# An audio tower in one kernel: first feed-forward results scattered in token order, second attention with folded weights and the shared expert inside its batch steps, last sum with eight buffers

### What is the reference?

```python
h = h + L0_attn(layernorm(h))
# first feed-forward: each token goes through one of 8 experts
idx = argmax(softmax(xf @ Wg + bg)); y = gelu(xf @ W1[idx] + b1) @ W2[idx] + b2
h = h + y
# second attention: one head, linear, with a decay per query token
q, k, v = x @ Wq.T, x @ Wk.T, x @ Wv.T            # x = layernorm(h)
weights = exp(log(sigmoid(x @ Wd.T + bd) + 1e-8) * clip(s - t - 1, 0)) * (s > t)
h = h + (((q @ k.T) / sqrt(256) * weights) @ v) @ Wo.T * out_scale
# second feed-forward: 4 of 32 experts for each token, and one shared expert
h = h + routed(layernorm(h)) + (silu(x @ Wg_shared) * (x @ Wu_shared)) @ Wd_shared
```

### Which lines change?

In the first feed-forward each row in `xs` gets a 257th number, the row that it has in token order. VectorE reads it from the loaded tile (`destination`), and GpSimd scatters the tile's results into `ys` in token order with one indirect DMA; a row whose number is 0 (filling) is sent out of bounds and not written. The copy of the chosen expert's first weights (`select`) moves from GpSimd to VectorE, and a tile's load now also waits until `destination` has read the buffer. The second attention reads `ys` with plain DMAs from the sync queue.

In the second attention the matrices Wk, Wq and Wv, Wo are multiplied once ahead of the steps, so that a step has two projections in place of four, and the decay logit is a 257th column of one of them. The shared expert's three products, its Silu, its product and its addition move from the loop behind into the steps, and the output's base rows are stored from there. The join holds all eight chunks in place of four. The core of the diff (the removed loop of the shared expert, declarations and the removed fetch on GpSimd are cut):

```diff
+XW = D + 1
+YROWS = 1 + B * N
...
+                dve.tensor_scalar(xn[:, slot, :, D], xn[:, slot, :, D], float(SLOTS * N), None, ALU.add)
                 dve.wait_ge(ln_pow, b + 1)
                 for it in range(2):
-                    e = dve.tensor_scalar(xn[:, slot, it, :], h[:, bass.ds(b * (2 * D) + D * it, D)], mv[:, it, 0:1],
+                    e = dve.tensor_scalar(xn[:, slot, it, 0:D], h[:, bass.ds(b * (2 * D) + D * it, D)], mv[:, it, 0:1],
                                           rstd[:, it:it + 1], ALU.subtract, ALU.mult)
...
             def load(s, r, i):
                 if i is not None:
                     sp.wait_ge(xgt_full, s - RING + 1)
+                    sp.wait_ge(ydest_set, s - RING + 1)
                 first = sp.value_load(tab[0:1, bass.ds(s + TILES0, 1)], min_val=0, max_val=E0 * XROWS - 128)
                 sp.dma_start(xg[:, r, :], xs[bass.ds(first, 128), :]).then_inc(x_in[r], 16)
...
+            def select(s, r):
+                if not (isinstance(s, int) and s < RING):
+                    dve.wait_ge(a_full, s - RING + 1)
+                e = expert(s)
+                dve.tensor_copy(w1s[:, r, :], w1[:, bass.ds(e * (DC * D), DC * D)]).then_inc(w1_set, 1)
+
+            def destination(s, r, i):
+                dve.wait_ge(x_in[r], 16 * i + 16)
                 dve.wait_ge(y_out[r], 16 * i)
+                dve.tensor_scalar(spare[:, r:r + 1], xg[:, r, D:XW], 0.0, float(2 * YROWS), ALU.is_equal,
+                                  ALU.mult).then_inc(spare_set, 1)
+                dve.wait_ge(spare_set, s + 1)
+                dve.tensor_tensor(ydest[:, r:r + 1], spare[:, r:r + 1], xg[:, r, D:XW], ALU.add).then_inc(ydest_set, 1)
+
+            def bias2(s, r, par, e):
                 dve.wait_ge(y_full, s + 1)
                 dve.tensor_tensor(yo[:, r, :], pB[par][:, 0:D], b2[:, bass.ds(e * D, D)], ALU.add).then_inc(y_set, 1)
+
+            for r in range(RING):
+                select(r, r)
 
             def steps(i):
                 for n in range(ROUND):
                     s = ROUND * i + n
                     if isinstance(s, int) and s == TILES0:
                         return
-                    bias2(s, n % RING, n % 2, (ROUND // RING) * i + n // RING, expert(s))
+                    destination(s, n % RING, (ROUND // RING) * i + n // RING)
+                    bias2(s, n % RING, n % 2, expert(s))
+                    if not (isinstance(s, int) and s + RING >= TILES0):
+                        select(s + RING, n % RING)
...
+            def scatter(s, r):
+                pool.wait_ge(y_set, s + 1)
+                wait_for(pool, y_ready, s)
+                pool.tensor_tensor(scrap[0:1, 4:5], scrap[0:1, 2:3], scrap[0:1, 3:4], ALU.add).then_inc(y_ready, 1)
+                pool.indirect_dma_start(ys[:, :], bass.IndirectOffsetOnAxis(ap=ydest[:, r:r + 1], axis=0),
+                                        yo[:, r, :], None, bounds_check=YROWS - 1, oob_is_err=False).then_inc(y_out[r], 16)
...
+            def fetch(b, par):
+                sp.dma_start(yg[:, par, :, :], rows_of(ys, b, 1)).then_inc(y_in[par], 16)
...
+            for half in range(DC):
+                for c in range(DC):
+                    mm = pe.matmul(psc[:, D * half:D * half + D], wraw[:, 1, c, 128 * half:128 * half + 128],
+                                   wraw[:, 0, c, :], start=(c == 0), stop=(c == DC - 1))
+            mm.then_inc(turned, 1)
+            pe.wait_ge(turned_out, 2)
+            for half in range(DC):
+                for c in range(DC):
+                    mm = pe.matmul(po[:, D * half:D * half + D], wraw[:, 2, c, 128 * half:128 * half + 128],
+                                   woT[:, c, :], start=(c == 0), stop=(c == DC - 1))
...
             def step(s):
                 k = s.k
                 if s.now:
                     pe.wait_ge(s_out, k + 1)
                     pe.wait_ge(v_out, k + 1)
...
+                    wait_for(pe, o_added, k)
+                    pe.matmul(po[0:HT, 0:D], sc[:, 0:HT], v[:, 0, :], start=True, stop=False)
+                    pe.matmul(po[0:HT, 0:D], sc[:, HT:2 * HT], v[:, 1, :], start=False, stop=True)
+                    pe.matmul(po[0:HT, D:2 * D], sc[:, 2 * HT:3 * HT], v[:, 1, :], start=True,
+                              stop=True).then_inc(o_full, 1)
+                if s.past:
+                    pe.wait_ge(norm4, k)
+                    if s.next:
+                        pe.wait_ge(t3_out, k + 2)
+                    else:
+                        pe.wait_ge(t4_out, k - 1)
+                    turn(t4_full, xr[:, 1 - s.par, :, 0:D])
                 if s.next:
                     pe.wait_ge(t3_out, k + 2)
-                    wait_for(pe, k_out, k + 1)
+                    wait_for(pe, v_out, k + 1)
                     for it in range(2):
                         for c in range(DC):
...
+                            mm = pe.matmul(pv[0:HT, it, 0:D + 1], xT[:, c, HT * it:HT * it + HT], wvo[:, c, :],
+                                           start=(c == 0), stop=(c == DC - 1))
+                    mm.then_inc(v_full, 1)
+                    wait_for(pe, sh_added, k - 1)
+                    for half in range(DC):
                         for c in range(DC):
-                            mm = pe.matmul(po[0:HT, D * it:D * it + D], rT[:, c, HT * it:HT * it + HT], wT[:, 3, c, :],
-                                           start=(c == 0), stop=(c == DC - 1))
-                    mm.then_inc(o_full, 1)
+                            mm = pe.matmul(pG[:, N * half:N * half + N], wqk[:, c, 128 * half:128 * half + 128],
+                                           xT[:, c, :], start=(c == 0), stop=(c == DC - 1))
+                    mm.then_inc(g_full, 1)
                 if s.past:
                     pe.wait_ge(t4_out, k)
                     pe.wait_ge(run_set, k)
...
                             mm = pe.matmul(psm[0:HT, E * it:E * it + E], xTr[:, c, HT * it:HT * it + HT], gT[:, c, :],
                                            start=(c == 0), stop=(c == DC - 1))
                     mm.then_inc(l_full, 1)
+                    wait_for(pe, sa_set, k - 1)
+                    for n in range(2):
+                        for c in range(DC):
+                            mm = pe.matmul(pgu[:, N * n:N * n + N], swg[:, c, I1 * n:I1 * n + I1], xTr[:, c, :],
+                                           start=(c == 0), stop=(c == DC - 1))
+                    mm.then_inc(sgu_full, 1)
                 if s.next:
...
+                    pe.wait_ge(g_out, k + 2)
+                    wait_for(pe, s_out, k + 1)
+                    for st in range(2):
                         for c in range(DC):
-                            mm = pe.matmul(pv[0:HT, D * it:D * it + D], xT[:, c, HT * it:HT * it + HT], wT[:, 2, c, :],
-                                           start=(c == 0), stop=(c == DC - 1))
-                    mm.then_inc(v_full, 1)
+                            mm = pe.matmul(psc[0:HT, HT * st:HT * st + HT * (st + 1)], G[:, c, HT * st:HT * st + HT],
+                                           xT[:, c, 0:HT * (st + 1)], start=(c == 0), stop=(c == DC - 1))
+                    mm.then_inc(s_full, 1)
+                if s.soon:
+                    pe.wait_ge(norm3, k + 3)
+                    if s.past:
+                        pe.wait_ge(t4_out, k)
+                    elif k > -2:
+                        pe.wait_ge(t3_out, k + 2)
+                    turn(t3_full, xn)
                 if s.past:
                     pe.wait_ge(hots_set, k)
                     pe.matmul(psm[0:HT, 0:E], g.upb[:, :], hots[:, 0, :], start=True, stop=True)
...
                     pe.matmul(psm[0:HT, E:2 * E], g.onesb[:, 0:HT], hots[:, 0, :], start=False, stop=True)
                     pe.matmul(psm[0:HT, 2 * E:3 * E], g.onesb[:, 0:HT], hots[:, 0, :], start=True, stop=False)
                     pe.matmul(psm[0:HT, 2 * E:3 * E], g.onesb[:, 0:HT], hots[:, 1, :], start=False, stop=True).then_inc(rank_full, 1)
...
+                    pe.wait_ge(sa_set, k)
+                    if s.next:
+                        pe.wait_ge(g_out, k + 2)
+                    else:
+                        pe.wait_ge(sh_added, k - 1)
+                    for it in range(2):
+                        mm = pe.matmul(pG[0:HT, D * it:D * it + D], a[:, HT * it:HT * it + HT], swd[:, :],
+                                       start=True, stop=True)
+                    mm.then_inc(sdn_full, 1)
 
             run_steps(pe, step)
...
             def step(s):
                 k = s.k
...
                 if s.past:
                     act.wait_ge(t4_full, k)
                     act.copy(xTr[:, :, :], halves(pT)).then_inc(t4_out, 1)
-                    act.copy(g.xTs[:, :, bass.ds(N * k - N, N)], halves(pT)).then_inc(t4_kept, 1)
                 if s.next:
-                    act.wait_ge(q_full, k + 2)
-                    act.copy(qT[:, :, :], halves(pq)).then_inc(q_out, 1)
```

(111 more changed lines are left out.)

214 lines of the change are left out of this document (67 added, 147 removed).

### What does the profiler show before the change?

The page is one execution under the profiler, slowest core; times in us unless marked ns, Lnnn a source line. Parts: engine busy times, 40 slices in busy tenths (PEclk is TensorE's granted clock), DMA queues, the critical chain, the costliest instruction groups (busy, mean ns, idle before and its releaser), DMA issues. The chain is left out here.

```text
span 1395.1 us, 26627 instructions
## 1 busy us (share of the span) xinstructions
PE 1114.5 (80%) x7278; PEld 889.9 (64%) x7279; DVE 779.9 (56%) x3468; ACT 650.2 (47%) x1873; POOL 925.3 (66%) x963
## 2 busy tenths in 40 slices
PE   5589999999999999985654996988888859788720
PEld 3367777777777777764543775877777748566510
DVE  2577677777777777763765112566666644334321
ACT  2167677777777777773101333544444431122200
POOL 0399889899989898972554223477778673177740
PEclk7799999999999999998555998999999879899965
DMA  3200000000000000003982332122221002599977
GB/s 119 71 16 16 16 16 15 15 15 15 15 15 15 15 15 0 1 1 95 308 271 83 106 113 84 29 75 77 75 61 32 7 4 74 162 238 227 222 162 246
DMA packets 94346, 109.60 MB, mean 79 GB/s; under 512 B 28331, under 2 KB 80101, under 8 KB 94156
## 3 DMA queue, kind: packets, MB, share of 16 engines
q1 hardware_dynamic: 60492, 83.35, 19.1%
q0 software_dynamic: 33792, 25.52, 9.8%
HBM read 59.31 MB, written 57.56 MB: 84 GB/s over the span
## 5 line engine op out<-in xcount | busy, mean ns | idle before, releaser
L474 ACT ACTIVATE pr<-sm,nmax 125x125 f32<-125x125 f32 (+1 forms) x512 | 224.5, 443 | 3.9 <-DVE nmax L618 3.7
L714 POOL TENSOR_TENSOR pr<-pr,rinv 125x250 f32<-125x250 f32 (+1 forms) x256 | 202.9, 813 | 16.7 <-DVE rinv L625 16.7
L702 POOL TENSOR_TENSOR rot<-rot,cst 128x500 f32<-128x500 f32 x128 | 150.5, 1176 | 71.2 <-DVE rot L636 69.4
L1800 POOL DMA_INDIRECT xe<-c_xr,c_rowi x128 | 155.1, 1211 | 38.9 <-issue 38.3
L618 DVE CUSTOM_DVE_ANT_0 sm<-Sp,cst 125x125 f32<-125x125 f32 (+1 forms) x512 | 150.0, 349 | 46.7 <-issue 46.7
L481 ACT COPY prT<-PT 125x750 f32<-125x750 f32 x128 | 100.6, 786 | 129.0 <-PE PT L342 128.9
L342 PEld LDWEIGHTS PT<-cst,pr 125*125 125x125 f32 x768 | 93.3, 188 | 52.3 <-issue 50.8
L342 PE MATMUL PT<-cst,pr 125*125 125x125 f32 x768 | 116.6, 288 | 9.9 <-POOL pr L714 9.6
L333 PE MATMUL Sp<-kT,qT 64*125 64x125 f32 (+1 forms) x1024 | 117.0, 347 | 0.2 <-DVE nmax L618 0.2
L371 PE MATMUL Pj<-wo,oT 128*125 128x256 f32 x768 | 102.6, 283 | 1.4 <-DVE oT L603 1.4
L371 PEld LDWEIGHTS Pj<-wo,oT 128*125 128x125 f32 x768 | 98.9, 188 | 5.7 <-DVE oT L603 1.6
(11 more groups left out here) (296 smaller groups left out, 2658.0 us busy)
## 6 DMA issues: line engine op xcount, KB each, us to landing
xe<-b_zero SPq DMA_DIRECT2D x16, 530.0 KB, 9.5
d_x<-xe SPq DMA_DIRECT2D x32, 265.0 KB, 4.4
d_wgu<-in_L_ffn_w_gate_up_dram SPq DMA_DIRECT2D x32, 256.0 KB, 3.9
xin<-in_x_dram SPq DMA_DIRECT2D x16, 500.0 KB, 3.6
b_xg<-xs SPq DMA_DIRECT2D x39, 128.0 KB, 2.1
ys<-b_yo SPq DMA_DIRECT2D x39, 128.0 KB, 1.7
acc<-b_zero SPq DMA_DIRECT2D x9, 512.0 KB, 10.5
b_w<-in_L_ffn_W_dram SPq DMA_DIRECT2D x16, 256.0 KB, 5.8
```

The source lines that it names most:

```text
L474: e = act.activation(pr[:, t % 2, hd, c], sm[:, t % 2, hd, c], ACT.Exp, bias=nmax[:, t % 2, it, hd:hd + 1], scale=-1.0, accum_out=sums[:, ...
L702: pool.tensor_tensor(turned, turned, cst[:, C_SIN:C_SIN + N].unsqueeze(1).broadcast_to([128, 2, N]), ALU.mult).then_inc(rot_set, 1)
L714: e = pool.tensor_tensor(part, part, rinv[:, t % 2, :, it:it + 1].broadcast_to([HT, 2, HT * (it + 1)]), ALU.mult)
L1800: pool.indirect_dma_start(xe[:, :], bass.IndirectOffsetOnAxis(ap=rowi[:, par, it, c:c + 1], axis=0), xr[:, par, it, :], None, bounds_check ...
```

### How long did it take before?

| | before |
|---|---|
| median of 3 runs | 1390.38 us (1389.75 to 1395.78) |
| the profiled execution, its time | 1396.89 us |
| the profiled execution, its span | 1395.1 us |
| TensorE busy, of the span | 80% |
| VectorE / ScalarE / GpSimd busy, of the span | 56% / 47% / 66% |
| 800 to 840 us, expert tiles of the first feed-forward: TensorE busy, granted clock | 37.94 of 40 us, 1.00 |
| the load of one expert tile (`b_xg<-xs`), issue to landing | 2.1 us (median of 39) |
| 1000 to 1040 us, second attention: TensorE / VectorE / ScalarE / GpSimd busy, granted clock | 35.09 / 26.24 / 22.52 / 32.11 of 40 us, 0.91 |
| 1320 to 1395 us, end of the last scatters and join: DMA share, rate | 0.76, 205 GB/s |

### Faster or slower?

Run time went down by 1.7%.

The changed kernel takes 1365.79 us (median of 4 runs, 1363.67 to 1371.23); the kernel before took 1390.83 us beside it (4 runs). The ratio is 0.9825, with a 95% interval of 0.9801 to 0.9848: about 25 us less. The profiled execution took 1363.73 us, with a span of 1361.9 us.

A forecast was written before the change was run, and what follows sets the result against it. Stages follow each other, each with its own bound: 1390 - 25 (end of second attention) - 8 (its start and the join) + 4 (steps) + 17 (first feed-forward's tiles) = 1378 us, range 1350 to 1404 us.

The forecast's parts named there:

- The end of the second attention: Behind the last scatter: moving the shared expert's loop into the steps frees about 25 us, the largest gain.
- landing and barrier: After the last scatter to the experts, before the next stage starts: 2 to 3 us allowed.
- The steps: Second attention's 16 steps, 17.0 us each before: nothing gained, between 8 us less and 10 us more, 4 us slower summed.
- The ring: In each step, scores through normalization, turn, projections, Ln, Exp, Silu, product back to scores: about 16.5 us, 17.6 at lower clock.
- The tiles of the first feed-forward: Loads wait for VectorE's `destination`: about 2.6 to 3.0 us a tile against 2.25, 14 to 29 us lost, 17 taken.
- The start of the second attention: Plain fetches at the start of that stage gain perhaps 4 us.
- The join: At the kernel's end: a longer run of loads gains perhaps 4 us, as it stays near its DMA rate.

### Why the time came close, and which steps of the prediction failed

The forecast was 1378 us, 12 us less than before; 1365.8 us came, 25 us less, twice the forecast gain. The main cause of the measured outcome is the second attention: from its first addition of a fetched batch to the next stage's first load it took 331.9 us before and 287.7 us after, 44 us less, of which 25 us are the end of the stage and 19 us the steps. The join gave 13.6 us more. The first feed-forward took back 31 us: its tiles 27 us, the start of the attention 4 us.

- **The end of the second attention: 25 us off, forecast and measured.** The shared expert's loop ran behind the last scatter, and the next stage waited for it: 30.8 us before, 5.7 us after. With that loop put back alone, the stage's end was 31.3 us again. What follows the last scatter takes more than the 2 to 3 us that the forecast allowed for landing and barrier: 4.5 us from the end of the last scatter's issue (1179.46 us) to that load (1183.92 us).
- **The steps: forecast 4 us slower, measured 19 us faster.** This step failed, and it is the largest miss. The forecast saw that GpSimd loses 4 us of fetches, but let another ring, through ScalarE's four tables, take the step back to 16.5 us, or 17.6 us at a lower clock, and then took 4 us more out of its own bounds of 8 us less to 10 us more, without a reason. The ring is the right one: with one more change of ScalarE's table in each step (1.28 us, with 0.2 us of work behind it), the step went from 15.3 to 17.07 us. Its length was mis-sized. It measures 15.3 us, at a granted clock of 0.94, and in most steps again in the kernel with four join buffers, at 0.90. Which part of the ring was taken too long stays open, as the forecast does not set the parts out. The step of before was taken too short: 17.0 us is a single pair of additions, while GpSimd's rounds there, from one instruction to the same one of the next step, are 17.3 to 17.6 us. GpSimd's queue had been the bound: before, it waited 0.3 of 140 us for another engine, and with the indirect fetch put back on it alone its rounds took 17.3 us, and the last steps, without a fetch, 15.3 us. In the kernel before with only token order and plain fetches, the steps took 284.0 us instead of 301.1, so the fetch gives most of the gain. Folding the weights gives about 11 us more by the difference of two kernels, and the shared expert in the steps takes about 9 us back (282.0 us with it, 272.7 without); both are little more than the 8 us by which the same steps differ from trace to trace, but the times of these kernels agree with both to about 2 us.
- **The tiles of the first feed-forward: forecast 17 us slower, measured 27.** The mechanism was right: the load of a tile waits for VectorE to take row numbers from the old one. The term was mis-sized within its forecast bounds of 14 to 29 us: 3.04 us a tile instead of 2.25. With six buffers for the loads in place of three, and nothing else changed, the tiles took 86.4 us and the kernel 1341.14 us. The changed kernel thus still holds 25 us there.
- **The start of the second attention: forecast about 4 us faster, measured 3.7 us slower.** This step failed: it counted the fetch and left out what goes ahead of it. The plain fetch needs no row numbers and takes 5.0 us from its issue to the first addition (891.25 to 896.25 us), where the indirect one took 5.9 us (859.11 to 865.06 us). But the stage now opens 6.3 us after the last bias addition of the tiles (882.43 to 888.7 us), behind the last scatter; before it was 2.7 us (855.01 to 857.7 us). And the fetch is issued only at 891.25 us, 2.5 us after the opening, where GpSimd needed 1.4 us. In the program the sync engine clears semaphores ahead of it; that this takes the 2.5 us was not tried.
- **The join: forecast 4 us, measured 13.6.** The reason given, that the join stays near its DMA rate, is wrong. It stood at 211 to 222 GB/s in its middle, since a new pair of loads waited for a store to free its buffer; with eight buffers no load waits, and the rate goes to 411 GB/s. With four buffers put back alone the join took 46.9 us instead of 33.1.

That the total came out within its range is luck in part, because the misses partly cancelled: the tiles cost 10 us more than forecast and the start 8 us more, while the steps gave 23 us more and the join 10 us more; together that is 15 us off the forecast, to 1363 us. The same account by kernels that were timed, as ratios to the kernel before: token order and plain fetches alone gave 1.0110, which is 15 us slower; with folded weights and the join's eight buffers it was 0.9933, another 25 us off; with the shared expert in the steps it was 0.9825, the last 15 us.

### What carries over to other kernels?

Work on an engine that is full sets the step even when no wait in the profile names it: the sign is a queue whose next instruction comes after nothing but its own issue time, and then taking 4 us of issues off it is worth its share until the next ring binds; size that ring from instructions that have been seen at that clock. A field that travels in a tile's row (here its row number) ties the tile's buffer to whoever reads it last, so a late reader off the main path needs more buffers (six in place of three gave the 27 us back here) or an early copy, which was not tried. A round of loads and stores with few buffers can look busy at a DMA share of 0.7 and still be at half its rate.

### What did the runs show of the hardware that was not expected?

- The join moves 411 to 412 GB/s, loads and stores together, on one core. The Trainium skill (HBM Reference, Specifications (TRN2)) gives about 358 GB/s as a core's share and about 425 GB/s for a core that streams alone; the 411 GB/s lie between, as fits a kernel on one core.
- TensorE's granted clock in the steps differs from kernel to kernel: 0.94 in the changed kernel, 0.90 in two other traces with the same steps, 0.78 with the shared expert back in its own loop, 0.80 with one more table in each step. With the shared expert in its own loop one projection took 3.63 us at a clock of 0.50 and the next one 1.90 us (the granted levels are 1.2 and 2.4 GHz). The clock there fell between 1013 and 1014 us, behind waits of 1.47 and 0.83 us, and stayed low over the 4.07 us without work and until after 1023 us. So the steps with the least work did not have the highest clock; what set the clock, and how much of the steps' time it cost, was not tried.
